# Starting the last mixture's base expert ahead of the ranking, with the dispatch steps directly behind the prefix counts

**Profiler page.** The page is one execution under the profiler, slowest core; times in us unless marked ns, Lnnn a source line. Parts: engine busy times, 40 slices in busy tenths (PEclk is TensorE's granted clock), DMA queues, the critical chain, the costliest instruction groups (busy, mean ns, idle before and its releaser), DMA issues.

```text
span 2521.0 us, 38340 instructions
## 1 busy us (share of the span) xinstructions
PE 2297.4 (91%) x14192; PEld 2006.1 (80%) x14192; DVE 1701.1 (67%) x3984; ACT 1220.3 (48%) x2321; POOL 434.4 (17%) x315
## 2 busy tenths in 40 slices
PE   4999969969999999999999999999999939999995
PEld 4898857858788788788788788788787828999995
DVE  5443456777767767767767777777777774567765
ACT  3111123346555555555555555555555522566663
POOL 3000022210001001000000000010000033566763
PEclk8777779979999999999999999999999969999998
DMA  6000000010000000000000000000000012355654
GB/s 205 1 0 0 0 10 19 10 34 1 1 1 18 1 1 18 1 1 18 1 14 5 1 18 1 1 18 1 1 1 1 1 35 77 123 194 179 198 189 164
DMA packets 70287, 98.29 MB, mean 39 GB/s; under 512 B 6652, under 2 KB 60927, under 8 KB 70144
## 3 DMA queue, kind: packets, MB, share of 16 engines
q1 hardware_dynamic: 66400, 87.96, 10.9%
q0 software_dynamic: 3744, 8.43, 0.9%
HBM read 79.77 MB, written 18.43 MB: 39 GB/s over the span
## 4 chain that ended last, share of the span: by engine, by line
PE 70%; DVE 15%; issue 6%; DMA 3%; ACT 3%; POOL 2%; SPq 1%; DVEq 0%; ACTq 0%; POOLq 0%
PE bank L1815 57%; PE bank L2199 6%; DVE x L1446 4%; PE bank L1939 3%; DVE pT_lo L1417 3%; DVE zT_lo L1424 1%; POOL egu_lo L835 1%; PE bank L1920 1%; PE bank L1946 1%; POOL parts L844 1%; DMA raw_gu<-in_gu_dram 1%; DVE prob L1397 1%; DVE QT_lo L1371 1%; DVE stats L944 1%; DMA parts<-ys,xg 1%
## 5 line engine op out<-in xcount | busy, mean ns | idle before, releaser
L1768 ACT ACTIVATE pT_hi<-bank 128x512 fp32r<-128x512 f32 (+3 forms) x640 | 326.6, 533 | 409.8 <-PE bank L2199 409.7
L1417 DVE TENSOR_TENSOR pT_lo<-bank,pT_hi 128x512 fp32r<-128x512 f32 (+3 forms) x640 | 377.6, 606 | 117.3 <-ACT pT_hi L1768 104.6
L1740 ACT ACTIVATE prob<-prob,nmax 128x1024 f32<-128x1024 f32 (+7 forms) x384 | 343.0, 895 | 77.1 <-DVE nmax L1405 76.8
L1397 DVE TENSOR_SCALAR_CACHE_REDUCE prob<-bank 128x512 f32<-128x512 f32 (+2 forms) x576 | 321.7, 593 | 0.0
L2199 PE MATMUL bank<-ident,prob 128*128 128x128 f32 x2176 | 320.6, 272 | 0.0
L2199 PEld LDWEIGHTS bank<-ident,prob 128*128 128x128 f32 x2176 | 264.9, 140 | 54.5
L1815 PE MATMUL bank<-pT_hi,V_hi 128*128 128x512 f32 (+3 forms) x640 | 261.3, 408 | 33.8 <-DVE pT_lo L1417 33.6
L1815 PE MATMUL bank<-KT_hi,QT_hi 128*128 128x512 f32 (+3 forms) x640 | 260.4, 407 | 26.8 <-DVE prob L1397 24.9
L1815 PE MATMUL bank<-pT_hi,V_lo 128*128 128x512 f32 (+3 forms) x640 | 234.3, 366 | 0.0
L1815 PE MATMUL bank<-KT_hi,QT_lo 128*128 128x512 f32 (+3 forms) x640 | 233.7, 365 | 0.0
L1815 PE MATMUL bank<-KT_lo,QT_hi 128*128 128x512 f32 (+3 forms) x640 | 233.2, 364 | 0.0
(11 more groups left out here) (328 smaller groups left out, 5523.4 us busy)
## 6 DMA issues: line engine op xcount, KB each, us to landing
raw_gu<-in_gu_dram SPq DMA_DIRECT2D x48, 704.0 KB, 4.2
raw_dn<-in_down_dram SPq DMA_DIRECT2D x24, 640.0 KB, 4.3
rows<-blank SPq DMA_DIRECT2D x1, 5934.0 KB, 30.3
xg<-rows SPq DMA_DIRECT2D x23, 258.0 KB, 2.8
part<-parts SPq DMA_DIRECT2D x8, 512.0 KB, 7.2
wmod<-in_wmod_dram SPq DMA_DIRECT2D x2, 1536.0 KB, 9.6
x<-in_x_dram SPq DMA_DIRECT2D x4, 512.0 KB, 8.7
wkq<-in_w_k_dram SPq DMA_DIRECT2D x16, 128.0 KB, 2.2
```

The lines of the kernel that those rows point to most:

```text
L1397: ins = dve.tensor_scalar(p[:, at0 + c * CH:at0 + c * CH + n], b[:, 0:n], 1.0, LOWEST, ALU.mult, ALU.max, accum_out=p[:, at0 + width + c:a ...
L1417: dve.tensor_tensor(pT_lo[:, s, r0:CH], bank[S_RING + s][:, r0:CH], pT_hi[:, s, r0:CH].bitcast(F32), ALU.subtract).then_inc(s_plo, 1)
L1740: return act.activation(p, p, ACT.Exp, bias=nmax[:, q, r:r + 1], accum_out=rsum[:, half, q, r:r + 1])
L1768: act.activation(pT_hi[:, s, r0:CH], bank[S_RING + s][:, r0:CH], ACT.Copy).then_inc(s_phi, 1)
```

**Old kernel.**

- time, median of 3 runs: 2517.33 us (2512.52 to 2525.2)
- profiled execution: 2522.8 us, span 2521.0 us
- TensorE matmul busy: 2297.4 us, 91%
- VectorE busy: 1701.1 us, 67%
- ScalarE busy: 1220.3 us, 48%
- GpSimd busy: 434.4 us, 17%
- mean granted TensorE clock: 0.939

**Reference program.**

```python
x = x + ga * _L1_attn_ref(h, ...)                 # 16 heads, causal softmax
h = _layernorm(x, axis=-1) * (1 + cb) + sb
# H, I, E, TOP_K = (256, 704, 8, 2)
base_y = _silu_mul_mlp(xt, base_gate_up, base_down)     # silu(x@Wg) * (x@Wu) @ Wd
rw = jax.nn.softmax(xt @ gate_w.T, axis=-1)
top_w, top_e = jax.lax.top_k(rw, TOP_K)
top_w = top_w / top_w.sum(axis=-1, keepdims=True)
...
out = jnp.einsum('eti,eih->eth', silu(g) * u, expert_down)
x = x + gb * (einsum('eth,te->th', out, combine) + base_y)
```

**Change tried.** ScalarE and VectorE split the base weights in place of GpSimd, under two new semaphores: ScalarE copies the gate and up weights before it scales the first chunk, VectorE subtracts after the second chunk of `xrow`. Three quarters of the last norm's statistics move to the last head's outputs. TensorE runs the base expert's first chunk of units before the prefix counts; the rank steps are woven into those units, two after each, and all steps of the dispatch run in one piece behind the counts.

```diff
@@ SyncE @@
-                sp.wait_ge(m_raw[1], 2)
+                sp.wait_ge(b_lo, 1)
                 for k in range(KB):
                     load_gu(first, k)
-                sp.wait_ge(m_raw[1], 5)
+                sp.wait_ge(b_lo, 3)
                 load_dn(first)
@@ GpSimd @@
-                split(1, 0, raw_gu, (egu_hi[0], egu_lo[0]), raw_dn, (edn_hi[0], edn_lo[0]),
-                      [(e_gu[0], 16), (e_gu[1], 16), (e_dn, 32)])
@@ VectorE, norm @@
+                    if n == 3 and c == 1:
+                        base_weights()
                     if c >= 2:
                         turned(c - 2)
+            def base_weights():
+                dve.wait_ge(b_hi, 1)
+                dve.tensor_tensor(egu_lo[0][:, :, :], raw_gu[:, :, :], egu_hi[0][:, :, :].bitcast(F32), ALU.subtract).then_inc(b_lo, 1)
+                dve.wait_ge(e_const, 9)
+                dve.wait_ge(e_dn, 32)
+                dve.tensor_tensor(raw_dn[:, :, :], raw_dn[:, :, :], gates[1][:, 1:2, :].to_broadcast(list(raw_dn.shape)),
+                                  ALU.mult).then_inc(b_lo, 1)
@@ VectorE, ranks: a yield after each of its 8 steps @@
@@ VectorE, experts @@
-                ranks(1, in_turn(m_top[1], 2))
-                dve.tensor_scalar(chosen[:, :, :], rank[:, :, :], 2.0, None, ALU.is_lt).then_inc(e_mask, 1)
+                dve.wait_ge(b_hi, 2)
+                dve.tensor_tensor(edn_lo[0][:, :, :], raw_dn[:, :, :], edn_hi[0][:, :, :].bitcast(F32), ALU.subtract).then_inc(b_lo, 1)
+                ranked = ranks(1, in_turn(m_top[1], 2))
...
-                at = work.next()
-                dve.wait_ge(work_full, at + 1)
-                dve.tensor_copy(place[:, :, :].rearrange("p t e -> p (t e)"), bank[at % WORK][:, 0:(NT + 1) * E]).then_inc(work_free, 1)
-                dve.wait_ge(work_free, at + 1)
...
-                        for _ in range(4):
-                            next(routed, None)
+                        if c == 0:
+                            for _ in range(2):
+                                next(ranked, None)
                     base_lo(c * FT + FT - 1)
-                    if c == NC_ - 1:
+                    if c == 0:
+                        for _ in ranked:
+                            pass
+                        dve.tensor_scalar(chosen[:, :, :], rank[:, :, :], 2.0, None, ALU.is_lt).then_inc(e_mask, 1)
+                        at = work.next()
+                        dve.wait_ge(work_full, at + 1)
+                        dve.tensor_copy(place[:, :, :].rearrange("p t e -> p (t e)"), bank[at % WORK][:, 0:(NT + 1) * E]).then_inc(work_free, 1)
+                        dve.wait_ge(work_free, at + 1)
                         for _ in routed:
                             pass
+                    if c == NC_ - 1:
                         turned_lo(0, number(0))
@@ VectorE, attention outputs @@
+                    if j == H1 - 1 and q < NC_ - 1:
+                        dve.wait_ge(x_done[2], added.at() + 1)
+                        dve.wait_ge(s_free, work_s.at() + S_RING)
+                        statistics(3, range(q * TC, (q + 1) * TC))
...
-                norm(3)
+                norm(3, NT - TC)
@@ ScalarE, norm @@
+                if n == 3:
+                    for k in range(KB):
+                        act.wait_ge(e_gu[k], 16)
+                    act.activation(egu_hi[0][:, :, :], raw_gu[:, :, :], ACT.Copy).then_inc(b_hi, 1)
@@ ScalarE, experts @@
-                act.wait_ge(m_top[1], 10)
-                act.activation(sc[:, :, :], sc[:, :, :], ACT.Exp).then_inc(m_exp[1], 1)
+                act.wait_ge(b_lo, 2)
+                act.activation(edn_hi[0][:, :, :], raw_dn[:, :, :], ACT.Copy).then_inc(b_hi, 1)
...
+                    if c == 0:
+                        work.next()
+                        act.wait_ge(m_top[1], 10)
+                        act.activation(sc[:, :, :], sc[:, :, :], ACT.Exp).then_inc(m_exp[1], 1)
@@ TensorE, experts @@
-                counted()
-                pe.wait_ge(m_raw[1], 2)
+                pe.wait_ge(b_lo, 1)
                 for c in range(NC_):
...
                     if c == 0:
-                        pe.wait_ge(m_raw[1], 5)
+                        counted()
+                        pe.wait_ge(b_lo, 3)
                         pe.wait_ge(m_top[1], 3)
```

More of the change, by code:

```diff
@@ L351, in two_blocks @@
         e_glo = sem("e_glo")
+        b_hi = sem("b_hi")
+        b_lo = sem("b_lo")
         e_dhi = sem("e_dhi")
@@ L1104, in ranks @@
                 done(dve.tensor_copy(sc[:, :, :].rearrange("p t e -> p (t e)"), bank[SIDE][:, 0:NT * E]))
+                yield
                 done(dve.tensor_reduce(top[:, :], sc[:, :, :], AX.X, ALU.max))
+                yield
                 row = sc[:, :, :].rearrange("p t (a e) -> p t a e", a=1).to_broadcast([P, NT, E, E])
@@ L1132, in mixture @@
                 done = in_turn(m_top[n], 2)
-                ranks(n, done)
+                for _ in ranks(n, done):
+                    pass
                 for _ in shares(n, done):
@@ L1633, in next_hi @@
                     act.activation(egu_hi[half][:, k, :], raw_gu[:, k, :], ACT.Copy).then_inc(e_ghi, 1)
-                work.next()
                 for c in range(NC_):
```

**Estimate beforehand.** TensorE bounds nearly all, VectorE the stretch from the attention's last output to the base expert; base matmuls 31.4 us sooner, less the mask wait and counts, leave the down projections 19.8 us sooner: 2497 us, range 2487 to 2508.

**After the run.** The kernel needs nearly the same time, 0.39% less.

| | before | after |
|---|---|---|
| median of 20 runs | 2517.68 us (2504.62 to 2530.01) | 2505.22 us (2497.37 to 2521.51) |
| ratio after / before | | 0.9961, 95% interval 0.9943 to 0.9978 |
| span of the profiled execution | 2521.0 us | 2516.9 us |
| VectorE busy / GpSimd busy | 1701.1 / 434.4 us | 1688.0 / 413.0 us |
| mean granted TensorE clock | 0.939 | 0.936 |

The kernel is faster, by 0.39% or 9.8 us (0.0039 of 2517.68; the two medians differ by 12.5), about half of what was forecast. The profiled execution after took 2518.75 us, well above the median, and its last head's first output begins 7.0 us later than in the profile before, all of it in code that the change does not touch. "The attention's end" is VectorE's small memset behind the last output, at 2021.53 us before and 2033.97 us after.

What follows compares the result with a forecast made beforehand.

Steps and rivals of the forecast that it cites:

- The main cause of the gain: Last norm: GpSimd's base-weight split coincides with VectorE's slow router cast, 4.84 us, and first eight tiles, 17.38 us.
- the scores 16.5 us sooner: Router's scores before the base expert: ready at 2048.9 instead of 2065.4.
- the 1.4 us for the statistics moved into the attention: Last head: four tiles' statistics before the last zT_lo delay the attention's end by 1.4 us.
- the later steps by the weights' arrival: After the attention: weights land near 2029.8, ScalarE's copy ends at 2032.4, VectorE's low part and gating at 2037.4.
- the sum: Chain of times from the attention's end to the first down projection, at 2078.3 instead of 2098.09.
- TensorE would wait 4.2 us for the mask: Behind the first chunk's base units: TensorE is through at 2066.7, the mask ready near 2070.9, a new 4.2 us wait.
- the counts would take 7.4 us: Prefix counts on TensorE, behind the mask: 7.4 us, ending at 2078.3, where the down projections begin.
- six units 17.8 us: Base expert's first chunk: six units of 2.8 us each on TensorE, from 2048.9 to 2066.7.
- the clock as the way to a slower kernel: Downs and second chunk: half clock makes about 48 us of work cost 24 more, 2522 us; slower 0.03.
- the forecast of 19.8 us: Base expert's first down projection: 19.8 us sooner, with the experts shifting as a whole.
- the scatters of the token rows: GpSimd's row scatters, 45 us from 2112.3: start some 30 us sooner and stay off the path.
- four microseconds of statistics: Last norm behind the attention: needs 4.0 us less with the statistics moved.

**Why the prediction was right in its mechanism and about twice too large.**

**The main cause of the gain was named, and it holds.** GpSimd's split of the base weights held VectorE up in the last norm. Without it the cast of the router takes 0.17 instead of 4.84 us and the first eight tiles 2.67 instead of 17.38. With the split alone moved to ScalarE and VectorE the kernel took 2504.0 us, ratio 0.9956 (0.9933 to 0.9979); the whole change measures 0.9961 (0.9943 to 0.9978). The prediction put the scores 16.5 us sooner on the clock of the run, with the attention's end 1.4 us later, so 17.9 us from that end; from there they come at 26.0 and 26.5 us in two profiles after, at 43.5 and 42.2 in two before.

**The step that failed first is the 1.4 us for the statistics moved into the attention.** I counted only the four tiles ahead of the last low part of the attention's outputs (`zT_lo`). There are three such groups; each stands on VectorE ahead of a low part that TensorE waits for, and each costs about 1.5 us: 4.5 us in all. TensorE waits 1.12, 2.52 and 3.33 us behind them, and none, 1.02 and 1.83 us with the statistics back behind the attention. From the first of these outputs to the attention's end it takes 53.9 and 55.5 us with them, 48.4 in both profiles before, and 49.3 with the statistics put back in the changed kernel. Behind the attention they buy 0.6 us in one profile of the changed kernel and nothing in the other (the low part of the gate and up weights begins 9.27 and 9.84 us after its end, 9.87 with the statistics back), because the norm waits there for the weights' transfer (3.90 us of idle time on ScalarE) and the copy of 2.55 us. I had put the later steps by the weights' arrival in the sum, and did not draw the conclusion that the move is then all loss. With the statistics back the kernel took 2501.39 us, ratio 0.9938 (0.9911 to 0.9964); that this is faster than the change itself is read from the 4.5 us in the traces, not from the two intervals, which overlap.

**The new order of base expert and counts: the wait came as forecast, the end of the sum did not.** I said that TensorE would wait 4.2 us for the mask behind the first chunk's units, and it waited 4.20; that the counts would take 7.4 us, and they took 7.3. The 4.2 is in part luck: both of its ends came sooner, the mask 46.3 us after the attention's end instead of 48.0 and the end of the units 42.3 instead of 43.8. The sum gave six units 17.8 us, though six of its own 2.8 us make 16.8; at full clock they took 16.0. And it stopped at the first down projection. Stretches of TensorE, the counts and the first down projections after, then the first units and the first down projections before (busy time of TensorE's matmuls and weight loads, VectorE, ScalarE and GpSimd, then the granted clock and the DMA share and GB/s):

```profile
2080.50:2087.70 7.20, 7.20 (x35) 7.20 (x35) 0.00 (x0) 1.84 (x3) 0.00 (x0) 0.50 0.01 2
2087.70:2098.70 11.00, 11.00 (x69) 10.87 (x70) 6.78 (x28) 0.00 (x0) 1.96 (x2) 0.73 0.41 145
```

```profile
2080.30:2098.10 17.80, 17.80 (x68) 14.24 (x69) 9.32 (x26) 5.06 (x9) 0.00 (x0) 0.86 0.10 25
2098.10:2106.40 8.30, 8.30 (x69) 8.17 (x68) 4.24 (x13) 1.75 (x3) 0.00 (x0) 1.00 0.57 212
```

Behind the wait the granted clock is at half (0.50), and stays there into the down projections, which take 11.0 us to the first addition to x instead of 8.3: 2.7 us back. The kernel before pays for its own wait of 7.7 us for the mask, in the counts (0.50 as well) and the first units. From the last transposes of the scores to that addition it takes 38.8, 38.7 and 38.6 us in three profiles with the new order and 41.4 and 41.4 in two with the old, all with the counts at a clock of 0.50; where the clock rose within the counts (0.68 and 0.71) it takes 34.3 with the new and 37.1 with the old. So at like clock starting the base expert 32 us sooner is worth 2.7 to 2.8 us, and the order alone measured 0.9984 (0.9953 to 1.0014), no effect that can be told. I had named the clock as the way to a slower kernel, at 24 us; it came, with 2.7 us in the down projections, of which the faster units gave 1.8 back.

**One profile stood for the kernel.** The 76.6 us from the attention's end to the first down projection was 71.0 in a second profile of the same kernel, in which the clock rose sooner (counts 5.3 us at 0.71 instead of 7.2 at 0.50, units 15.4 at 1.00 instead of 17.8 at 0.86). The sum rested on the longer one.

**The sum, with what was measured.** In the first pair of profiles the forecast of 19.8 us becomes 14.7: 4.1 less for the last head's outputs (53.9 us instead of 48.4 and the 1.4), 2.7 less for the down projections at the lower clock, 1.7 more because the first down projection came 53.7 us after the attention's end instead of 55.4. Means of two profiles each: the first addition to x comes 17.2 us sooner after the attention's end (82.1 less 64.9), the last head's outputs take 6.3 us longer (54.7 less 48.4), together 10.9 us. Measured were 9.8 us, between 5.5 and 14.4 by the interval. Of the 6.3 us, 4.5 are the statistics themselves. Some 0.9 to 1.0 is a last output at half clock (0.50 from 2030 to 2034 us), which also came in the profiles of the two kernels that had the split off GpSimd and no moved statistics, and in none of the three that had it on GpSimd; why is open. The rest, 0.8 us of the mean, comes from 1.6 us in the second profile after alone, between the second and the third output, where the granted clock is 0.92 instead of 1.00. From the first addition to x to the experts' first scatter of results it takes 106.5 to 106.6 us in all seven profiles, so nothing is gained or lost there, and the scatters of the token rows, which begin 62.5 us after the attention's end instead of 90.8, stay off the path as forecast. The experts' stretch behind it read 3.6 us longer in the first pair of profiles and 2.6 in the second, but its spread in one and the same kernel is 3.5 us, so whether any of it belongs to the change is open; with it the means would give 7.8 us, also inside the interval.

**The range and the chances.** The median of 2505.22 us lies inside the range of 2487 to 2508, yet its fall of 0.39% is under the 0.5% to which I gave 0.87. With the three groups of statistics and the clock priced, the sum would have been near the 14.7 us of the first pair, and with a second profile of the kernel before it would have come below the 12.6 us that 0.5% asks for; a kernel whose runs spread over 25 us, with one profile read, did not bear a 0.87.

**What to carry to other kernels.**

Before moving work off the tail of a stage, ask what ends the wait of the next stage: here a transfer and a copy did, so that four microseconds of statistics bought 0.6 at most and cost 4.5 where they were put, ahead of operands that TensorE waits for. When a VectorE instruction takes many times its usual time while GpSimd works, price GpSimd's work by the time that it holds VectorE, not by its own place off the path. And starting the large block sooner is worth only what it hides: the prefix counts had to be paid either side of it. In either order TensorE waited for the mask ahead of them, 4.2 or 7.7 us, and the granted clock was at half behind that wait.

**What the runs showed of the hardware that was not expected.**

VectorE got about one instruction through for each of GpSimd's. In the first profile of the kernel before GpSimd ran five instructions of the split, up to 2049.35 us, and in that time VectorE finished the cast, a subtraction of 0.17 us in the gap behind GpSimd's first instruction, and, by 0.15 us later, four tiles (6.21, 3.64, 2.90 and 3.6 us beside 6.13, 3.42, 2.75 and 3.42 of GpSimd's):

```profile
2033.41 16.09 DVE L983 TENSOR_SCALAR xrow<-x,msum,rstd 128x256 f32<-128x256 f32 x4
```

With the split on GpSimd and only the order changed, GpSimd's first two instructions ran 4.88 and 6.14 us; VectorE's cast, issued as that began, took 4.89 us where it takes 0.17 alone, and the longest single tile took 6.21 us where the usual one takes 0.41. The hold-up came to the same whichever instructions it fell on: 4.67 us on the cast and 14.71 on eight tiles in one profile of the kernel before, and in the other, where the cast was through first, twelve tiles took 23.38 us, some 19.4 more than at 0.334 us each. The line of the tiles in that kernel, and in the one with only the split moved (min, median and max in ns, then first and last start):

```profile
L981 DVE TENSOR_SCALAR xrow<-x,msum,rstd x16: 401/408/6207, 2033.3 to 2055.0; 128x256 f32<-128x256 f32 x16
```

```profile
L983 DVE TENSOR_SCALAR xrow<-x,msum,rstd x16: 403/407/410, 2018.8 to 2029.5; 128x256 f32<-128x256 f32 x16
```

By the Trainium skill, SBUF — State Buffer, section "SBUF: two separate sides", a GpSimd instruction and a VectorE instruction that runs in a two-port mode (or has two inputs in SBUF, where GpSimd's reads SBUF) contend for a shared pair of ports: whichever starts first holds it by an exclusive lock for its whole instruction, and the other waits it out. The traces agree on the wait: 6.21 us for a tile beside a GpSimd instruction of 6.14. No run here shows in which mode the cast and the tiles ran.

The same code differs much between executions. In two profiles of the kernel before, the linear attention and all ahead of it, which no run here changed, ended at 341.98 and 322.92 us:

```profile
341.98 0.15 POOL L775 MEMSET low<- 128x64 f32 x1 [94.76 <-DVE rms L1083]
```

```profile
322.92 0.15 POOL L775 MEMSET low<- 128x64 f32 x1 [91.78 <-DVE rms L1083]
```

That is 19.1 us, with a mean granted clock of 0.71 against 0.75 between 63 and 252 us, and it is nearly the whole difference of the two profiled times (2522.8 and 2502.14 us) and twice the effect of the change. Only differences taken inside one trace, or medians of many runs, say anything on an effect of this size.
